# Two more jobs of a macaron layer computed by seven block products, with the mixing moved two jobs forward

### What is the reference?

```python
x = L0_attn_x                                   # [16, 256, 256] float32
x = x + 0.5 * ffn(layernorm(x), ...)            # first pass
x = x + attn(layernorm(x), weight, bias, decay) # the mixing: out = x @ (Wr + Wc) + bias
x = x + 0.5 * ffn(layernorm(x), ...)            # second pass, the same weights
...
def ffn(input):
    x = fwht(x * SU_ug) / 64
    x_up = x @ W_up.T * (Wscale_ug[:1024] * 64)     # 256 -> 1024
    x_gate = x @ W_gate.T * (Wscale_ug[1024:] * 64) # 256 -> 1024
    x = silu(x_gate) * x_up
    x = fwht(x * SU_dp) / 64
    return x @ W_down.T * (Wscale_dp * 64)          # 1024 -> 256
...
# Wr[i, j] = w0[i] * clip(d0, 0.9, 1) ** (j - i), Wc[i, j] = w1[j] * clip(d1, 0.9, 1) ** (j - i), j >= i
```

### What does the change do?

Jobs 0 to 9 now run directly, and jobs 10 to 15 as three pairs by the block products. The mixing of group g moves to job g + 2, right behind the update by the first pass, and its last two additions move into the next job. ScalarE normalises for it behind the silu of chunk 5, and the scans move from chunks 5 and 6 to 6 and 7. The second set of combined weights is made by GpSimd (the sums of the high and low parts) and VectorE (the rest), and no longer by GpSimd alone. The first pair's second group is normalised into a buffer of its own in job 8, and its input units come in another order. The diff, cut to its core:

```diff
-    PREP, MIX = 0, 1
-
-
-    MIX_JOB = [3, 4, 5, 6, 7, 8, 9, 10]
-    MIX_OF = {j: g for g, j in enumerate(MIX_JOB)}
+    PREP, MIX, XTRA = 0, 1, 2
+
+
+    MIX_OF = {g + 2: g for g in range(NGRP)}
...
-    NJC = 12
+    NJC = 10
     KC = NJC * NC
-    NP = 8
+    NP = 12
+    NS = NP // 4
+    D_SLOTS = [(1, 1, 1, 0), (1, 1, 1, 0), (1, 1, 1, 0), (1, 1, 0, 0), (1, 1, 1, 1), (1, 1, 1, 1), (0, 1, 2, 1),
+               (1, 1, 1, 1), (0, 1, 2, 1), (1, 1, 1, 1), (0, 1, 2, 1), (1, 1, 1, 1)]
+    EVICT_IN = {6: NJC, 8: NJC + 1, 10: NJC + 2}
     NSTEP = 6
     C11, C12, C22, C21 = range(4)
     A11, S1, S2, A12, S3, S4, A22 = range(7)
     S_MADE = {S1: 1, S3: 2, S2: 3, S4: 4}
+    IN_ORDER = [[A22, S1, A11, A12, S3, S2, S4]] + [[A11, S1, S2, A12, S3, S4, A22]] * (NS - 1)
...
+        wb6 = wb[:, :, :, :, :].rearrange("p a b c d -> p (a b c d)").rearrange("p (u s) -> p u s", u=6)
+        S_OF = [{S1: a[:, 0], S2: a[:, 1], S3: a[:, 2], S4: a[:, 3]} for a in (wb6, wn8[:, 2:6], wn8[:, 2:6])]
+        xn_x = wb6[:, 4:6].rearrange("p u (t d) -> p (u t) d", d=D)
+        xn_of = [xn[:, PREP], xn[:, MIX], xn_x]
+        p5c = {GATE: wn8[:, 0], UP: wn8[:, 1]}
...
+        GROUPS = [(2 + 2 * i, 3 + 2 * i) for i in range(NS)]
+        B_KIND = [XTRA] + [MIX] * (NS - 1)
+        B_LN = [0] + [NGRP + i for i in range(NS - 1)]
...
+        def combo_sums(eng, i, kind):
+
+            if i:
+                eng.wait_ge(tf_ready, 4 * i)
+            else:
+                eng.wait_ge(wlo_ready, 2 * NG)
+                eng.wait_ge(wd_T, 4)
+            for kb in range(KB):
+                eng.tensor_tensor(rec[:, kb], wug[:, kind, HI, kb, :], wug[:, kind, LO, kb, :], ALU.add)\
+                    .then_inc(rec_ready, 1)
+
+        def combos_t(eng, i, kind):
+
+            even, odd = ([rec[:, kb].rearrange("p (q e f) -> p q e f", q=4, e=2)[:, :, e] for kb in range(KB)]
+                         for e in range(2))
+            if i:
+                eng.wait_ge(wT_lo, 4 * i)
+            eng.wait_ge(rec_ready, 2 * i + 2)
+            eng.tensor_tensor(Tf[:, T1], odd[0], even[0], ALU.subtract).then_inc(tf_ready, 1)
+            eng.tensor_tensor(Tf[:, T3], odd[1], odd[0], ALU.subtract).then_inc(tf_ready, 1)
+            eng.wait_ge(tf_ready, 4 * i + 1)
+            eng.tensor_tensor(Tf[:, T2], odd[1], Tf[:, T1], ALU.subtract).then_inc(tf_ready, 1)
+            eng.wait_ge(tf_ready, 4 * i + 3)
+            eng.tensor_tensor(Tf[:, T4], even[1], Tf[:, T2], ALU.subtract).then_inc(tf_ready, 1)
+
+        def combos_lo(eng, i, kind):
+
+            for n, t in enumerate((T1, T3, T2, T4)):
+                eng.wait_ge(wT_hi, 4 * i + n + 1)
+                eng.tensor_tensor(wT[:, kind, :, t, LO], Tf[:, t], wT[:, kind, :, t, HI], ALU.subtract)\
+                    .then_inc(wT_lo, 1)
...
+            sp.wait_ge(x_mix, NGRP)
             for u in range(XU):
                 transpose_unit(XU + u)
-            for j in range(NJC - 1, NJ - 1):
+            store(NJC - 1)
+            store(NJC)
+            sp.wait_ge(step4_done[GATE], 4)
+            sp.wait_ge(step4_done[UP], 4)
+            for u in range(XU):
+                transpose_unit(2 * XU + u)
+            for j in range(NJC + 1, NJ - 1):
...
+            def x_first_sum(i):
+
+                b = B_KIND[i]
                 if i:
...
+                    pool.wait_ge(x_mix, NGRP)
+                if i == 2:
+                    pool.wait_ge(xl_ready, XU * i)
+                pool.wait_ge(xn_ready[b], (B_LN[i] + 1) * TT)
+                pool.tensor_tensor(x_source(i, S1), half_rows(b, 0), half_rows(b, 1), ALU.add).then_inc(s_ready, 1)
+
+            def x_third_sum(i):
+
                 pool.wait_ge(xn_ready[PREP], (NJC + i + 1) * TT)
-                pool.tensor_tensor(x_source(S3), half_rows(PREP, 0), half_rows(MIX, 0), ALU.subtract)\
+                pool.tensor_tensor(x_source(i, S3), half_rows(PREP, 0), half_rows(B_KIND[i], 0), ALU.subtract)\
                     .then_inc(s_ready, 1)
+
+            def x_other_sums(i):
+
                 pool.wait_ge(s_ready, 4 * i + 1)
-                pool.tensor_tensor(x_source(S2), x_source(S1), half_rows(PREP, 0), ALU.subtract).then_inc(s_ready, 1)
+                pool.tensor_tensor(x_source(i, S2), x_source(i, S1), half_rows(PREP, 0), ALU.subtract)\
+                    .then_inc(s_ready, 1)
                 pool.wait_ge(s_ready, 4 * i + 3)
-                pool.tensor_tensor(x_source(S4), half_rows(PREP, 1), x_source(S2), ALU.subtract).then_inc(s_ready, 1)
+                pool.tensor_tensor(x_source(i, S4), half_rows(PREP, 1), x_source(i, S2), ALU.subtract)\
+                    .then_inc(s_ready, 1)
 
             for j in range(NJC):
                 g = MIX_OF.get(j)
-                if j == NJC - 1:
-                    ln_scalars(MIX, NGRP)
                 if 1 <= j:
                     ln_scalars(PREP, j + 1)
                 if j == 1:
-                    w_combos(0, UP)
-                if j == 2:
-                    w_combos(1, GATE)
+                    combo_sums(pool, 0, UP)
+                    combos_t(pool, 0, UP)
+                    combos_lo(pool, 0, UP)
+                    combo_sums(pool, 1, GATE)
+                if j == NJC - 1:
+                    x_third_sum(0)
                 if g is not None:
                     ln_scalars(MIX, g)
+                    if j == NJC - 2:
+                        x_first_sum(0)
+                    if j == NJC - 1:
+                        x_other_sums(0)
+                    if g == 0:
+                        pool.wait_ge(wT_lo, 8)
                     mix_bias(g)
                     mix_weight(g, 0, xn[:, MIX], mixp, (xn_ready[MIX], g * TT + TT), mixp_ready)
                     mix_weight(g, 1, mixv, mixv, (mixv_ready, 2 * g + 2), mixv_weighted)
-            x_combos(0)
-            ln_scalars(MIX, NGRP + 1)
-            ln_scalars(PREP, NJC + 1)
-            x_combos(1)
-            for u in range(XU):
-                x_unit_lo(pool, XU + u)
+                if j == NJC - 3:
+                    ln_scalars(XTRA, 0)
+            for i in range(1, NS):
+                ln_scalars(MIX, B_LN[i])
+                ln_scalars(PREP, NJC + i)
+                x_first_sum(i)
+                x_third_sum(i)
+                x_other_sums(i)
+                for u in range(XU):
+                    x_unit_lo(pool, XU * i + u)
...
-                downs(0 if v == 6 else 1)
+                downs(D_SLOTS[v][0])
                 step_2(GATE, v)
                 if v:
                     step_4(UP, v - 1)
-                downs(1)
+                downs(D_SLOTS[v][1])
                 step_3(GATE, v)
                 step_1(UP, v)
-                downs(0 if v == 3 else 2 if v == 6 else 1)
+                downs(D_SLOTS[v][2])
                 step_4(GATE, v)
                 step_2(UP, v)
-                downs(0 if v < 4 else 1)
+                downs(D_SLOTS[v][3])
...
+                elif kind == GATE:
+                    sc.wait_ge(mixu_ready, 2 * NGRP)
...
-                if j in (1, 2) and c >= 6:
+                if j == 1 and c >= 6:
                     for t in ((T1, T3) if c == 6 else (T2, T4)):
-                        w_combo_hi(j - 1, (UP, GATE)[j - 1], t)
+                        w_combo_hi(0, UP, t)
+                if K == 2 * NC + 3:
+                    for t in (T1, T3, T2, T4):
+                        w_combo_hi(1, GATE, t)
                 if c == (5 if j == 1 else 3) and 1 <= j:
                     normalise(PREP, j + 1, (j + 1) % NGRP)
                 if j == NJC - 1:
-                    for u in {4: (A11, S1), 5: (S2, A12, S3), 6: (S4, A22)}.get(c, ()):
-                        x_unit_hi(u)
-                if c == 4 and j in MIX_OF:
-                    normalise(MIX, MIX_OF[j], MIX_OF[j])
+                    for u in {0: (A22, S1), 4: (A11, A12), 6: (S3, S2), 7: (S4,)}.get(c, ()):
+                        x_unit_hi(0, u)
                 sc.wait_ge(gate_done, K + 1)
                 if K >= NB:
                     sc.wait_ge(a32_ready, K - NB + 1)
@@ -1057,8 +1118,10 @@
                     wd_square(0)
                 if K == 4:
                     normalise(PREP, 1, 1)
-                if c == 2 and j == NJC - 1:
-                    normalise(MIX, NGRP, 5)
+                if c == 5 and j in MIX_OF:
+                    normalise(MIX, MIX_OF[j], MIX_OF[j])
+                if c == 2 and j == NJC - 2:
+                    normalise(XTRA, 0, GROUPS[0][1])
...
+            def mix_sum(g):
+                dve.wait_ge(mixu_ready, 2 * g + 2)
+                dve.wait_ge(mixv_weighted, g + 1)
+                dve.tensor_tensor(mixu, mixu, mixv, ALU.add).then_inc(mixu_summed, 1)
+
+            def mix_end(g):
+                dve.wait_ge(bias_added, g + 1)
+                dve.wait_ge(mixu_summed, g + 1)
+                dve.tensor_tensor(xs[:, g, :, :], mixx, mixu, ALU.add).then_inc(x_mix, 1)
+
             for K in range(KC):
```

(145 more changed lines are left out.)

9 lines of the change are left out of this document (removed).

### What does the profiler show before the change?

How to read it: one execution, slowest core, us unless ns; L and a number is a source line. 1 busy time by engine, 2 the same in 40 slices (tenths; PEclk the granted TensorE clock), 3 DMA queues, 4 the chain that set the end, 5 groups by cost and what they waited for, 6 DMA issues and landing times.

```text
span 522.8 us, 8352 instructions
## 1 busy us (share of the span) xinstructions
PE 515.9 (99%) x3162; PEld 313.0 (60%) x3162; DVE 396.5 (76%) x696; ACT 262.3 (50%) x462; POOL 181.9 (35%) x191
## 2 busy tenths in 40 slices
PE   7999999999999999999999999999999999999997
PEld 6544565565655655655656656656665555666686
DVE  8987776656988879698896979879775778565552
ACT  4896664446253453525436352452764876454510
POOL 1877497435143241524315143342501570000000
PEclk9999999999999999999999999999999999999999
DMA  8802020201102020110201102030171053000012
GB/s 264 341 1 41 0 42 1 41 2 21 20 1 40 2 41 0 22 21 1 41 1 20 21 1 42 1 80 1 42 140 43 0 101 82 0 25 19 0 41 82
DMA packets 45041, 22.06 MB, mean 42 GB/s; under 512 B 38828, under 2 KB 41672, under 8 KB 45000
## 3 DMA queue, kind: packets, MB, share of 16 engines
q1 hardware_dynamic: 45000, 21.52, 16.0%
HBM read 7.88 MB, written 4.19 MB: 23 GB/s over the span
## 4 chain that ended last, share of the span: by engine, by line
PE 92%; DVE 3%; ACT 2%; issue 1%; POOL 0%; ACTq 0%; DVEq 0%; POOLq 0%
PE Dn L713 27%; PE G L698 15%; PE U L698 15%; PE T L698 14%; PE U L737 5%; PE G L737 4%; PE T L737 3%; PE G L607 1%; PE T L713 1%; PE Dn L730 1%; PE G L713 1%; DVE a L1266 1%; PE T L591 1%; PE T L730 1%; PE G L666 1%
## 5 line engine op out<-in xcount | busy, mean ns | idle before, releaser
L713 PE MATMUL Dn<-wdn,act 128*128 128x256 f16 x1272 | 156.2, 273 | 0.1
L1001 ACT ACTIVATE act<-a 128x512 f16<-128x512 f32 x116 | 73.1, 630 | 162.9 <-DVE a L1266 151.5
L713 PEld LDWEIGHTS Dn<-wdn,act 128*128 128x128 f16 x1272 | 124.4, 98 | 37.1 <-issue 0.5
L1271 DVE SCALAR_TENSOR_TENSOR act<-act,a 128x512 f16<-128x512 f16 x116 | 100.8, 870 | 0.1
L698 PE MATMUL G<-xT,wug 128*128 128x512 f16 x390 | 95.0, 379 | 0.5 <-ACT wug L886 0.5
L698 PE MATMUL U<-xT,wug 128*128 128x512 f16 x390 | 94.8, 379 | 0.0
L1266 DVE SCALAR_TENSOR_TENSOR a<-U,beta,sil 128x512 f32<-128x512 f32 x67 | 50.0, 746 | 46.1 <-ACT sil L1051 27.1
L698 PE MATMUL T<-xT,wug 128*128 128x512 f16 x348 | 79.8, 379 | 0.0
L698 PEld LDWEIGHTS U<-xT,wug 128*128 128x128 f16 x390 | 38.2, 98 | 46.0
L698 PEld LDWEIGHTS G<-xT,wug 128*128 128x128 f16 x390 | 38.0, 98 | 35.6 <-issue 1.4
L1051 ACT ACTIVATE sil<-G,sug 128x512 f32<-128x512 f32 x67 | 45.5, 679 | 19.7 <-PE G L698 19.6
(11 more groups left out here) (213 smaller groups left out, 621.3 us busy)
## 6 DMA issues: line engine op xcount, KB each, us to landing
xs<-in_L_attn_x_dram SPq DMA_DIRECT2D x7, 512.0 KB, 10.3
out_dram<-xs SPq DMA_DIRECT2D x14, 256.0 KB, 2.0
wn<-in_L_ffn_W_up_dram SPq DMA_DIRECT2D x4, 256.0 KB, 3.7
wn<-in_L_ffn_W_gate_dram SPq DMA_DIRECT2D x4, 256.0 KB, 3.9
wds<-in_L_ffn_W_down_dram SPq DMA_DIRECT2D x2, 512.0 KB, 6.3
xs<-in_L_attn_x_dram SPq DMA_DIRECT2D x2, 256.0 KB, 4.1
out_dram<-xs SPq DMA_DIRECT2D x4, 128.0 KB, 1.9
xT<-xhl SPq DMA_TRANSPOSE x23, 3.0
```

Of the source, the lines that this page charges most:

```text
L713: mm = pe.matmul(into[t // 2][:, (t % 2) * D:(t % 2 + 1) * D], acts[SLOT_OF[K]][:, a, t * P:(t + 1) * P], wdn[:, c, w, :], start=(c == 0 a ...
L1001: sc.activation(acts[SLOT_OF[K]][:, HI], a32[:, N % NB, :], ACT.Copy, scale=1.0 / LO_UP)\
L1271: dve.scalar_tensor_tensor(acts[SLOT_OF[K]][:, LO], acts[SLOT_OF[K]][:, HI], -LO_UP, a32[:, N % NB, :], ALU.mult, ALU.add).then_inc(alo_re ...
```

### What were the times without the change?

| What | Value |
|---|---|
| Median of 3 runs | 524.88 us (524.58 to 525.19) |
| The profiled execution's own time | 524.57 us |
| Its span | 522.8 us |
| TensorE busy | 515.9 us (99%) |
| VectorE busy | 396.5 us (76%) |
| ScalarE busy | 262.3 us (50%) |
| GpSimd busy | 181.9 us (35%) |
| Share of TensorE in the chain that ended last | 92% |

### What was expected?

TensorE, busy 99% of the span at full granted clock, was taken to bound the kernel where the change acts. 524.9 - 5.2 (fewer matmuls) + 2.7 (delay at the switch) = 522.4 us, range 519.7 to 524.9.

### Did it help?

The kernel now needs 0.91% more time.

The changed kernel takes 529.60 us (median of 4 runs, 528.50 to 530.86) against 524.87 us before: the ratio is 1.0091, with a 95% interval of 1.0078 to 1.0103. It is slower by 4.7 us, or 0.9%. The profiled execution took 530.86 us, with a span of 528.2 us; it is the slowest of the four. The mean granted clock was 0.994 in it and in the one of 529.94 us, and 0.997 in those of 528.50 and 529.25 us. The mixing of group g now stands in job g + 2 and stood in job g + 3 before: it moved forward by one job, not by two as the title has it.

The account below looks back on a forecast made before the run.

Parts of the forecast that it names:

- The saving: Two more jobs done as block products: 24 fewer TensorE matmuls of 512 columns at 0.216 us each, saving 5.2 us.
- the delay at the switch: From direct jobs to product stage: late y addition and late ScalarE copy together delay TensorE about 2.7 us, once.
- some 6 us later there: VectorE at the first y addition, after group 7's scans, sum, last addition and unit splits in the last direct job.
- 3.5 us of slack: Before the first y addition: VectorE idled 2.49 us, and TensorE took up the result at 394.98, after its end at 393.99.
- the copy's path: ScalarE's copy behind the last eviction slips too; before, it ended 1.1 us ahead of TensorE's need.
- Job 2 ... no wait there: Job 2 gets four combinations, four remainders and the first mixing; VectorE's idle time and three banks of slack prevent any wait.
- A pattern that ran without gaps: The further product steps repeat a pattern that already ran without gaps, so no added time was counted for them.
- The strongest way to the other side: Switch delay runs on through the first product step, costing 6.5 us or more, about 526.3 us; slower overall had chance 0.09.

### Why was the prediction wrong?

The prediction was 522.4 us, with a range of 519.7 to 524.9 and 0.78 on faster; measured were 529.6 us, slower by 4.7 us.

**The main cause.** The change puts the mixing of group 7, the last group, into the last direct job, where none stood before. VectorE comes late out of that job: its last eviction starts 5.0 us behind the start of the product stage, in place of 1.1 us ahead of it, and ScalarE's first copy, which stands behind it, ends 6.85 us behind the start in place of 1.5. TensorE waits 4.3 us for that copy and then works for some 5 us at the lower clock, which cost 2.4 us more in the profiled execution. The first y addition, VectorE's addition that the product steps wait for next, was late too: it ended 10.2 us behind the start in place of 4.2, and the kernel in which the copy came in time waited 4.1 us for it. With VectorE's part of that one group's mixing made small (8 columns a row in place of 256), the kernel took 522.75 us: 6.85 us of the outcome lie there.

**The saving was right.** 24 matmuls at 0.216 us, 5.2 us, were forecast. With VectorE's part of group 7's mixing and GpSimd's part of every group's made small, the kernel took 520.45 us, 4.2 us under the kernel before (524.70 us in the same series), and of the missing 1.0 us 0.8 us are a wait in the further product steps. The Trainium skill, "TensorE: Matmul & The Clock Gate", Part 1, gives 215.7 ns from start to start for 512 columns at the full clock; the trace agrees, with 0.65 us for three.

**The step that failed is the size of the delay at the switch from the direct jobs to the product stage.** The prediction said that VectorE would be "some 6 us later there" against 3.5 us of slack, and priced the delay at 2.7 us. Measured was 8.5 us later, and 6.7 us for TensorE (4.3 us of waiting and 2.4 us of lower clock). It named the copy's path too, with 1.1 us of slack; that is the one which ended the wait: the copy came 5.4 us later, and 5.4 less 1.1 are the 4.3 us. The durations that it named for VectorE, 2.33 us a pair of scans and 1.22 us for the sum, are those of an undisturbed engine. The count was fair for VectorE's own work: with GpSimd's three operations of group 7's mixing made small and all of VectorE's work kept, the queue reached the y addition 5.3 us later than before (6.3 us behind the stage's start against 1.0), and the switch cost 1.8 us in waits (0.9 and 0.5 us by the profile's count, 1.1 and 0.7 from start to start), at the full clock; the kernel took 524.76 us. Two terms were left out:

- The holding by GpSimd. GpSimd's three operations for the mixing, 2.4 to 2.8 us each, now run in the last direct job, in the same chunks as VectorE's remainders and splits. In these traces an operation of VectorE with two inputs in SBUF that starts meanwhile ends only after GpSimd's: 2.42 us in place of 0.68 for one remainder, 3.44 in place of 1.29 for two splits. With GpSimd's part small both were back at 0.68 and 1.29 us. The holding makes VectorE 8.5 us later in place of 5.3, and the wait 4.3 us in place of 1.8. It could be read from the kernel before: in job 10 the remainder behind the first scans took 2.42 us, beside a GpSimd operation of 2.35 us that had begun 0.5 us earlier. The Trainium skill, "GPSIMD Engine Reference", section "1. Specifications", says that GpSimd's SBUF interfaces are shared with VectorE and contended by VectorE instructions with two SBUF inputs. The traces agree: the remainder is held, and the eviction, which has one input in PSUM, kept its 0.72 us beside GpSimd.
- The lower clock. In the profile of the changed kernel, with its wait of 4.1 us (4.3 from start to start), the granted clock was 0.66 on average from 335 to 345 us and 0.50 from 336 to 342, and three matmuls took 1.25 us in place of 0.65, which is the level of 1.2 GHz in place of 2.4. This cost 2.4 us. In two kernels with the same wait of 4.1 us (the normalising put ahead of the silu; the scans of group 7 put behind the evictions) TensorE's first three matmuls behind it still took 0.66 us, and the lower clock cost 1.7 us, so its price was not the same each time. Behind the waits of 0.9 and 0.5 us, with GpSimd's part of group 7 small, and behind the wait of 1.8 us in job 3, the clock stayed at 1.00.

**"Job 2 ... no wait there" failed too.** Job 2 itself had none, but VectorE left it late (the first pair of scans took 4.48 us in place of 2.33, and two remainders 2.18 and 2.41 us in place of 0.68), and in job 3 the down product waited 1.96 us for an eviction; a wait of 0.3 us of the same kind came in job 9. The prediction counted three banks of slack for the gate and up products and left out that in this program the down product's banks are handed over once a job, with no spare. With GpSimd's mixing operations small in every group both waits go, and the kernel took 522.53 us; between the two runs that have VectorE's part small and differ in GpSimd's, it is 522.75 against 520.45 us, or 2.3 us. Whether the second combinations on VectorE, 2.5 us of subtractions and 2.5 us of remainders in job 2, have a share in it was not tried by itself; nor was the share of the last two additions of the mixing, 1.21 and 1.22 us, which now stand in job 3 ahead of that eviction.

**"A pattern that ran without gaps" was nearly right.** The further steps brought one new wait, 0.8 us for a y addition.

**The strongest way to the other side** was named as a delay at the switch that costs 6.5 us or more, for about 526.3 us. The switch did cost that much (6.7 us in the profile, 6.85 us by the kernel with VectorE's part small), not by running on through the first step, but by the holding and the clock; the further 2.3 and 0.8 us made the rest. (By the prediction's own terms this way comes to 524.9 - 5.2 + 6.5 = 526.2 us.) The measured terms come to -5.2 + 6.7 + 2.3 + 0.8 = 4.6 us. The profiled span grew by 5.4 us, and of the other 0.8 us 0.7 stand already at the first matmuls, ahead of anything here (8.73 against 8.04 us). The medians differ by 4.7 us; that 4.6 comes so near to it is in part luck, as with 1.7 us for the clock the terms give 3.9.

**Two other stories fell.** The normalising behind the silu made the scans of xn longer (2.00 us against 1.34 with it ahead of the silu), but with it ahead the kernel still took 529.05 us (ratio to before 1.0068 to 1.0098): the longer scans did not set the end. And it is not enough to move the scans: with the scans of group 7 behind the last eviction, the copy that TensorE had waited for came in time, and 4.1 us of waiting appeared at the y addition, for 529.86 us. Whether the sum and the last addition behind the first y addition would have helped was not tried; they hold VectorE for 2.46 us there, so by the trace they could give back at most that much of the y addition's lateness.

### What carries over to other kernels?

When work is moved to where two engines meet at a fixed point, add up the second engine's queue up to that point, and add to every operation of VectorE with two inputs in SBUF what is left of the GpSimd operation that it falls into. Look for every buffer that is handed over with no spare, here the down product's banks once a job, as the place where lateness turns into a wait. A long wait of TensorE can cost more than its length: here 4.3 us drew 1.7 to 2.4 us behind it, while 1.8 us, and 0.9 and 0.5 us, drew nothing. And look in the trace before for the same meeting of operations: a duration far above its like, here 2.42 us for 0.68, is a price to carry over.

### What did the runs show of the hardware?

- VectorE's remainder (two inputs in SBUF) took 0.68 us alone and 2.42 us when it met a GpSimd operation of 2.36 us just begun. Over the kernel its mean was 0.91 us, and 0.74 us with GpSimd's mixing operations small: over 110 of them 18 us of VectorE's time (99.7 against 81.4). Before the change it was 0.87 us, so this cost had been there, off the path.
- GpSimd's operations grew too: its power operation on four columns a row took 1.45 us on average against 1.05 before, and the first weighting 3.00 us against 2.36. That the holding also goes the other way fits this, but no run tried it by itself.
- The lower clock did not always begin with the first work behind a wait: behind 4.1 us it was there at once in one profile, and only after three matmuls at the full clock in two others.
